# Expert router logits from rows that are not yet normalised, and gamma and beta applied later, in a two-layer graph and expert kernel

## Chip, cores and metric

The kernel runs on one core of one Trainium2 chip. The metric is the device time of one execution in microseconds (us). Five engines work side by side, each with its own instruction stream: TensorE (PE, with its weight loads shown as PEld), VectorE (DVE), ScalarE (ACT), GpSimd (POOL) and SyncE (SP), which here only issues DMAs. They wait for each other through semaphores.

## The reference, cut to what matters

Two layers of graph, mixing and feed-forward blocks run over 6250 rows of 256 numbers. The change concerns the end of the graph block of layer two and the expert block that follows it:

```python
# end of _L1_gnn_ref: batch norm over the rows, then added to x
out = (out - mu) / jnp.sqrt(var + BN_EPS) * gamma + beta
x = x + relu(out) + mix
# _L1_ffn_ref
mu = mean(x, -1); var = mean(square(x - mu), -1)
xn = (x - mu) * rsqrt(var + EPS) * gamma + beta
logits = xn @ Wr + br                       # 8 experts
top_vals, top_idx = top_k(logits, 2); w = softmax(top_vals)
for e in range(8):
    h = gelu(xn @ W1[e] + b1[e]); y_e = h @ W2[e] + b2[e]
    y = y + y_e * w_full[..., e]
return x + y
```

## The kernel before, in words

The rows lie in SBUF as 50 tiles of 125 rows (partitions) by 256 columns, in `R`; `XT` is a second buffer of that size, which each section uses anew. The program is a row of sections; between two of them stands a barrier of all engines.

The section that begins at line 2062 (the statistics section) ends the graph block. VectorE and ScalarE take the lengths of rows, TensorE sums rows (L2155) and squares (L2161), and then VectorE alone runs three operations over five tiles at a time, ten times over (L2130 to L2132, `WIDE = 5`): multiply, add beta, and relu plus the addition to `R`. Each waits for the one before through `ch.step`. TensorE and ScalarE have nothing to do meanwhile.

After a barrier the expert section begins (L2178). Its first part (`c1`) does this:

- SyncE's queue: four small loads, then the weights of eight experts (16 DMAs of 512 KB, L1311), their biases (L2252, L1307), and then, tile by tile as they become ready, two DMAs per tile that store the normalised rows to the HBM buffer `moe_rows` (L2257, 100 DMAs, 112 and 13 rows each).
- VectorE: `bn_stats` of 50 tiles (L176), mean and reciprocal deviation (`finish_stats_dve`, ScalarE takes the root, L204).
- A pipeline over 50 tiles: ScalarE subtracts the mean (`center`, L2377), VectorE multiplies by the reciprocal deviation and gamma (L2274) and adds beta (L2278), TensorE turns the tile (two transposes, L2409), ScalarE copies the turned tile out of PSUM (L2383), TensorE multiplies it by `Wr` (L2401) into one PSUM bank of logits.
- VectorE: bias (L2292), rank of the eight logits (L2299, L2300), place of each row in its expert's list (to L2323), the picks (L2327 to L2330) and numbers (to L2341). ScalarE's exponential (L2392) is asked for after the ranks and waited for at L2333.
- VectorE waits until all 100 stores have landed (`x_out`), because the next operations overwrite `XT`, where the normalised rows lie: ten batches of one-hot rows (L2347, L2350), which TensorE multiplies (L2424) to invert the list of places.

The second part (`c2`, L2430 on) runs 56 windows of 256 gathered rows. A window is: gather by GpSimd from `moe_rows` (L2459), four transposes (L2539), one copy of the turned rows to SBUF by ScalarE (L2513), 8 products with `W1` (L2551), four Gelu (L2523), 8 products with `W2` (L2562), addition of the bias (L2498), scatter (L2467). TensorE's order is: first product of window t, transposes of t+1, second product of t-1. The last part adds the results to the rows.

Of the kernel before, what the change touches and what calls it, by code (L numbers as in the profile page):

```python
# [12 lines left out]
F32 = mybir.dt.float32  # L13
# [88 lines left out]
def program(nc, a, out):  # L102
# [59 lines left out]
    pair_code = sbuf(top, "pair_code", [1, NW2], I32)  # L162
# [118 lines left out]
    def pairs_dve(dve, ch, tools, cum_at, first2, signs):  # L281
# [37 lines left out]
        ch.step(dve.tensor_scalar(pair_code[:], row[:, 0:NW2], float(OF_GROUP), None, ALU.add))  # L319
# [1742 lines left out]
    with s56, ExitStack() as ctx:  # L2062
# [9 lines left out]
        sm = sbuf(ctx, "s_sm", [P, 2 * NT])  # L2072
        s_row = psum(ctx, "s_row", 1)
        s_mean = psum(ctx, "s_mean", 1)
        s_var = psum(ctx, "s_var", 1)
        s_in, ss_done, moments, ss_whole, length_ready, unit_ready, summed, mu_ready, mu_given, c_ready, sq_ready, sq_used, var_ready2, sd_ready2 = (
# [9 lines left out]

        @block.sync
        def _(sp):
            for dst, name in ((gm, "gamma"), (bt, "beta")):
                sp.dma_start(dst[:], bcast_rows(a["L1_gnn_" + name], P)).then_inc(s_in, 16)  # L2090

        @block.vector
        def _(dve):
# [17 lines left out]
            dve.wait_ge(unit_ready, 1)  # L2111
            dve.wait_ge(summed, 1)
# [13 lines left out]
            WIDE = 5  # L2126
            every_tile = lambda x: x[:].unsqueeze(1).to_broadcast([P, WIDE, D])
            for i in range(NT // WIDE):
                o, r = (x[0:P, i * WIDE * TS:(i + 1) * WIDE * TS].rearrange("p (w d) -> p w d", w=WIDE) for x in (agg, R))
                ch.step(dve.tensor_tensor(o, o, every_tile(gv), ALU.mult))  # L2130
                ch.step(dve.tensor_tensor(o, o, every_tile(bt), ALU.add))
                ch.step(dve.scalar_tensor_tensor(out=r, in0=o, scalar=0.0, in1=r, op0=ALU.max, op1=ALU.add))  # L2132

        @block.scalar
        def _(act):
# [13 lines left out]
            act.activation(gv[:], gv[:], ACT.Sqrt).then_inc(sd_ready2, 1)  # L2149

        @block.tensor
        def _(pe):
# [6 lines left out]
            for t in range(NT):  # L2159
                pe.wait_ge(sq_ready, t + 1)  # L2160
                pe.matmul(s_var[0:P, 0, 0:D], ones[0:P, 0:P], sq_of(t), start=(t == 0), stop=(t == NT - 1), skip_group_check=True).then_inc(sq_used, 1)  # L2161

# [15 lines left out]
    with ExitStack() as ctx:  # L2178
# [11 lines left out]
        e_in, w_in = sem("e_in"), sem("e_w_in")  # L2190

        with ExitStack() as c1:
            wr = sbuf(c1, "e_wr", [128, 2 * KE])
            br = sbuf(c1, "e_br", [P, KE])
            gm = sbuf(c1, "e_gm", [P, D])
            bt = sbuf(c1, "e_bt", [P, D])
            xs = sbuf(c1, "e_xs", [128, 2 * TS])
            minus_mean = sbuf(c1, "e_minus_mean", [P, NT])
            lg = sbuf(c1, "e_lg", [P, NT * KE])
# [18 lines left out]
            ptr = psum(c1, "e_ptr", 2)  # L2218
            pl = psum(c1, "e_pl", 1)
            pn = psum(c1, "e_pn", 1)  # L2220
            pinv = psum(c1, "e_pinv", 1)
            xc_ready, x_scaled, xn_ready, xt_ready, xs_ready, lg_ready, exp_asked, exp_given, n_asked, n_given, tables, x_out, inv_ready, hots_ready, hots_used = (
                sem("e_" + s) for s in ("xc_ready", "x_scaled", "xn_ready", "xt_ready", "xs_ready", "lg_ready", "exp_asked", "exp_given",
                                        "n_asked", "n_given", "tables", "x_out", "inv_ready", "hots_ready", "hots_used"))
            minus_ready = sem("e_minus_ready")
            BATCH, PLACES = 10, 5
            ONE = BATCH * (128 + NHI)
# [17 lines left out]
            def _(sp):  # L2245
                for dst, v in ((gm, "gamma"), (bt, "beta"), (br, "br")):
                    sp.dma_start(dst[:], bcast_rows(a["L1_ffn_" + v], P)).then_inc(e_in, 16)
                load_rows(sp, wr[:], a["L1_ffn_Wr"]).then_inc(e_in, 16)
# [9 lines left out]
                sp.wait_ge(w_in, 16 * (2 * KE + 2))  # L2258
# [7 lines left out]
            def _(dve):  # L2266
                ch = chain("dve", dve)
                layer_stats(dve, ch, Rt)
                dve.tensor_scalar(minus_mean[:], mean[:], -1.0, None, ALU.mult).then_inc(minus_ready, 1)
                dve.wait_ge(e_in, 64)  # L2270

                def scale(t):
                    dve.wait_ge(xc_ready, t + 1)
                    dve.scalar_tensor_tensor(out=kept(t), in0=kept(t), scalar=rstd[:, t:t + 1], in1=gm[:], op0=ALU.mult, op1=ALU.mult).then_inc(x_scaled, 1)  # L2274

                def shift(t):
                    dve.wait_ge(x_scaled, t + 1)
                    dve.tensor_tensor(kept(t), kept(t), bt[:], ALU.add).then_inc(xn_ready, 1)  # L2278

                scale(0)  # L2280
                for t in range(1, NT):
                    scale(t)
                    shift(t - 1)
                shift(NT - 1)
# [3 lines left out]
                l3 = lg[:].rearrange("p (t e) -> p t e", e=KE)  # L2288
                r3 = rank[:].rearrange("p (t e) -> p t e", e=KE)
                ch.step(dve.memset(rank[:], 0.0))  # L2290
                dve.wait_ge(lg_ready, NT)
                ch.step(dve.tensor_tensor(l3, pl[0:P, 0, 0:NT * KE].rearrange("p (t e) -> p t e", e=KE),  # L2292
                                          br[:].unsqueeze(1).to_broadcast([P, NT, KE]), ALU.add))

# [38 lines left out]
                ch.step(dve.tensor_tensor(lg[:], lg[:], prod[:], ALU.mult))  # L2333
# [34 lines left out]
                for k in range(2):  # L2368
                    pick(k, lg[:], share[:])

            @block.scalar
            def _(act):
                finish_stats_act(act)
                act.wait_ge(minus_ready, 1)

                def center(t):
                    act.activation(kept(t), Rt(t), ACT.Identity, bias=minus_mean[:, t:t + 1]).then_inc(xc_ready, 1)  # L2377

                def store_xs(t):
                    act.wait_ge(xt_ready, t + 1)  # L2380
                    if t >= 2:
                        act.wait_ge(lg_ready, t - 1)
                    act.copy(xs[:, t % 2 * TS:t % 2 * TS + 2 * P], ptr[:, t % 2, 0:2 * P]).then_inc(xs_ready, 1)  # L2383

                for t in range(3):
                    center(t)
                for t in range(NT):
                    if t + 3 < NT:
                        center(t + 3)
                    store_xs(t)  # L2390
                act.wait_ge(exp_asked, 1)
                act.activation(lg[:], lg[:], ACT.Exp).then_inc(exp_given, 1)  # L2392

            @block.tensor
            def _(pe):
                pe.wait_ge(e_in, 64)

                def route(t):
                    pe.wait_ge(xs_ready, t + 1)
                    for k in range(2):  # L2400
                        mm = pe.matmul(pl[0:P, 0, t * KE:(t + 1) * KE], xs[:, t % 2 * TS + k * P:t % 2 * TS + (k + 1) * P], wr[:, k * KE:(k + 1) * KE], start=(k == 0), stop=(k == 1))  # L2401
                    mm.then_inc(lg_ready, 1)

                def transpose_x(t):
                    pe.wait_ge(xn_ready, t + 1)
# [232 lines left out]
```

## Time and profile before

| | us |
|---|---|
| median of 3 runs | 7127.7 (7125.2 to 7127.88) |
| the profiled execution's own time | 7166.21 |
| its span | 7164.4 |
| statistics section | 6414.2 to 6525.3 |
| expert section, first part | 6527.4 to 6678.4 |
| expert section, 56 windows | 6679.6 to about 7104 |

The profile is of one execution, so its times are compared with each other and a difference is then carried to the median. In the rows, times are us from the start of the span; an entry of a timeline gives start, duration, engine, line, operation, output<-input, and in brackets the idle time before it with what ended it. "SPq" is the time that SyncE's queue takes to issue DMAs. "PEclk" is the granted TensorE clock: 0.50 is 1.2 GHz, 1.00 is 2.4 GHz.

### The profile page before, as it was taken

Reading aid. Unit: us, or ns where it says so; the run is one execution under the profiler, and the core shown is the slowest. Engines: PE = TensorE matmul, PEld = TensorE weight load, DVE = VectorE, ACT = ScalarE, POOL = GpSimd, SP = SyncE. Lnnn points to the kernel's source line nnn. Section 1 sums busy time; section 2 is a strip of 40 time slices with the busy share of each in tenths; the row PEclk is TensorE's granted clock in tenths of the full one; section 3 lists DMA queues with packets and bytes.
Section 4 is the critical chain, followed back from the end, with each engine's and each line's share of the span. In section 5 each row is a group of like instructions: output and inputs, shape, how many; then the busy total and the mean of one; then the engine's idle time right before and its main releaser. Section 6 shows DMA issues by size and latency. Waiting matters only on the chain. (4 is left out here: it accounts for less than half of the span.)

```text
span 7164.4 us, 61702 instructions
## 1 busy us (share of the span) xinstructions
PE 3695.2 (52%) x15976; PEld 2712.3 (38%) x15976; DVE 3422.6 (48%) x6515; ACT 750.9 (10%) x1759; POOL 3454.9 (48%) x3683
## 2 busy tenths in 40 slices
PE   0001111111112649599899756666655555554896
PEld 0000000000000226499778633443443444434785
DVE  9843222222223984788853345555533333338413
ACT  8000000000000043100032200000000000003231
POOL 2767777677676000001501266666666666640353
PEclk9999999999999999799999877777777777775998
DMA  4333333333332000188700233333333333322124
GB/s 109 97 94 92 95 93 94 95 91 96 93 94 74 0 2 1 38 298 286 262 16 1 80 87 89 90 89 89 88 90 86 90 88 89 87 69 91 48 73 152
DMA packets 571660, 662.39 MB, mean 92 GB/s; under 512 B 196222, under 2 KB 429752, under 8 KB 571090
## 3 DMA queue, kind: packets, MB, share of 16 engines
q0 software_dynamic: 140640, 350.92, 16.3%
q1 hardware_dynamic: 293468, 198.84, 9.7%
q10 hardware_dynamic: 137238, 108.92, 5.1%
q8 instruction: 140, 2.29, 0.1%
q14 instruction: 174, 1.43, 0.1%
HBM read 518.73 MB, written 139.66 MB: 92 GB/s over the span
## 5 line engine op out<-in xcount | busy, mean ns | idle before, releaser
L1782 POOL DMA_INDIRECT rows<-projected_rows,pw_in x1564 | 1498.7, 958 | 914.2 <-issue 445.6
L2041 PE MATMUL pg<-rows,hot 128*125 x3328 | 1113.7, 480 | 942.0 <-DVE agg L1794 396.2
L706 POOL DMA_INDIRECT rows_by_src_a<-ring,pos_src x1216 | 1188.1, 977 | 482.2 <-issue 476.1
L1057 PE MATMUL pqkv<-hots 128*126 128x450 bf16 x1042 | 458.8, 595 | 1507.8 <-issue 1031.9
L2041 PEld LDWEIGHTS pg<-rows,hot 128*125 128x125 f32 x3328 | 731.9, 235 | 1310.2 <-issue 1201.8
L1794 DVE TENSOR_TENSOR agg<-agg,pg 125x256 f32 x832 | 346.8, 417 | 1223.2 <-remote 826.0
L1057 PEld LDWEIGHTS pqkv<-hots 128*126 128x126 bf16 x1042 | 193.5, 216 | 1773.8 <-issue 1122.4
L732 DVE TENSOR_TENSOR hots<-pctx,src_low 128x1800 bf16<-128x1800 f32 x131 | 264.7, 2021 | 965.8 <-remote 867.0
L1206 POOL DMA_INDIRECT z_rows<-in_L_gnn_z_in,z_idx x50 | 70.6, 1412 | 1105.4 <-ACTq L1166 1063.7
L1868 DVE SCALAR_TENSOR_TENSOR hot<-pw_in,m_block_first,g_numbers 128x250 f32<-128x250 f32 x832 | 392.4, 472 | 118.9 <-issue 91.9
L732 DVE TENSOR_TENSOR hots<-pctx,XT 128x1800 bf16<-128x1800 f32 x131 | 263.2, 2009 | 314.5 <-remote 198.0
L706 POOL DMA_INDIRECT rows_by_src_b<-ring,pos_src x347 | 335.8, 968 | 141.9 <-issue 140.4
L1152 PE MATMUL pqkv<-hots,XT 128*128 128x125 f32 x3024 | 340.7, 276 | 83.3 <-DVE hots L951 83.3
L1152 PEld LDWEIGHTS pqkv<-hots,XT 128*128 128x128 f32 x3024 | 340.5, 193 | 83.7 <-DVE hots L951 83.7
L951 DVE SCALAR_TENSOR_TENSOR hots<-XT,win_base,iota_f 128x750 f32<-128x750 f32 x252 | 250.4, 994 | 6.0 <-DMA XT<-rows_by_src_a 5.6
L204 ACT ACT_TABLE_LOAD x3 | 3.8, 1283 | 2336.4 <-DMA degree_counts<-hots 2336.4
L2551 PE MATMUL e_ph<-XT 128*128 128x256 f32 x896 | 205.6, 383 | 1.5 <-ACT XT L2513 0.8
L2498 DVE TENSOR_TENSOR XT<-e_py,e_b 128x256 f32<-128x256 f32 x112 | 47.5, 425 | 326.1 <-PE e_py L2562 324.6
L2562 PE MATMUL e_py<-e_w,XT 128*128 x896 | 202.5, 379 | 0.0
L2459 POOL DMA_INDIRECT XT<-moe_rows,e_row_from x112 | 108.4, 968 | 185.4 <-SPq L2431 151.6
L2467 POOL DMA_INDIRECT moe_results<-XT,e_row_to x112 | 120.0, 1072 | 160.5 <-DVE XT L2498 154.6
L1280 PE MATMUL pw<-hot,win 128*128 128x125 f32 x1344 | 167.9, 282 | 34.4 <-DVE XT L1223 18.6
(476 smaller groups left out, 5924.5 us busy)
## 6 DMA issues: line engine op xcount, KB each, us to landing
ring<-in_edge_attr SPq DMA_DIRECT2D x142, 704.0 KB
XT<-rows_by_src_a ACTq DMA_DIRECT2D x252, 387.0 KB, 3.9
win<-rows_by_src_b SPq DMA_DIRECT2D x112, 387.0 KB
rows<-projected_rows,pw_in POOLq DMA_INDIRECT x1564
rows_by_src_a<-ring,pos_src POOLq DMA_INDIRECT x1216
XT<-moe_results SPq DMA_DIRECT2D x25, 448.0 KB
e_w<-in_L_ffn_W SPq DMA_DIRECT2D x16, 512.0 KB
R<-in_x SPq DMA_DIRECT2D x1, 5600.0 KB
```

Of the source, the lines that this page charges most:

```text
L706: pool.indirect_dma_start(rows_a_d if c < CA else rows_b_d, bass.IndirectOffsetOnAxis(ap=pos_src[:, c:c + 1].bitcast(U32), axis=0), ring4[ ...
L732: dve.tensor_tensor(hots[:, o:o + width * LOW].rearrange("p (c n) -> p c n", c=width), numbers[:, 0:LOW].unsqueeze(1).to_broadcast([Q, wid ...
L951: dve.scalar_tensor_tensor(out=a_hot(g).rearrange("p (r n) -> p r n", r=R1), in0=keys.unsqueeze(2).to_broadcast([128, R1, P]), scalar=win1 ...
L1057: mm = pe.matmul(pqkv[0:ABREAST * HI, which, 0:ABREAST * LOW], hots[:, o + LO + j * HI:o + LO + (j + ABREAST) * HI], hots[:, o + j * LOW:o ...
L1152: mm = pe.matmul(pqkv[:, g % 4, 0:P], a_win(g)[:, r * (ED + 1):r * (ED + 1) + ED], a_hot(g)[:, r * P:(r + 1) * P], start=(r == 0), stop=(r ...
L1280: mm = pe.matmul(pw[:, s % 4, 0:P], win[:, s * RC + r * (ED + 1):s * RC + r * (ED + 1) + ED], hot[:, ((s % 4) * R1 + r) * P:((s % 4) * R1 ...
L1782: pool.indirect_dma_start(rows[:, (2 * (g % RU) + r) * D:(2 * (g % RU) + r + 1) * D], None, proj_d, bass.IndirectOffsetOnAxis(ap=pairs_of( ...
L1794: dve.tensor_tensor(tile, tile, pg[0:P, bank, 0:D], ALU.add).then_inc(acc_done, 1)
L1868: dve.scalar_tensor_tensor(out=hot[:, (s % 4) * 2 * P:(s % 4 + 1) * 2 * P].rearrange("p (r n) -> p r n", r=2), in0=keys.unsqueeze(2).to_br ...
L2041: mm = pe.matmul(pg[0:P, s % 4, 0:D], hot[:, ((s % 4) * 2 + r) * P:((s % 4) * 2 + r + 1) * P], rows[:, bass.ds(place_of(codes[g]) % RU * ( ...
L2551: mm = pe.matmul(ph[:, m, 0:MW], w1s[:, (2 * (t % 2) + k) * EXP_H + m * 128:(2 * (t % 2) + k) * EXP_H + (m + 1) * 128], xT[:, (2 * (t % 2) ...
L2562: mm = pe.matmul(py[:, v, 0:D], hT[:, (t % 2 * NH + m) * MW + v * 128:(t % 2 * NH + m) * MW + (v + 1) * 128], w2[:, bass.ds((e * NH + m) * ...
```

## The change

- The router moves into the statistics section. As soon as a group of five tiles of `R` is final (semaphore `r_ready`), TensorE turns tiles two by two (four transposes, `turn`), ScalarE copies 500 columns at once out of PSUM, and TensorE multiplies the un-normalised turned rows by `wg` = gamma x `Wr` (`route`, two pairs behind). The mean and the deviation are applied afterwards to the 125x400 logits, with two sums of `Wr` columns that TensorE makes (`s_pc`).
- `layer_stats` moves to the end of the statistics section, in front of the barrier; ScalarE's root for it follows the 25 copies.
- In the expert section the pipeline over tiles is gone. ScalarE writes (x - mean) / deviation in one operation per tile, 50 in a row. Gamma and beta are applied in the windows, where the turned rows are copied: two Identity activations of 256 columns with a scale and a bias per partition take the place of one copy of 512.
- The loads of gamma, beta, `br` and `Wr` move to the statistics section; gamma and beta are loaded a second time as columns behind the expert biases.
- The wait for all stores is split into five (`x_out[0..4]`, ten tiles each), one in front of each of the first five batches of one-hot rows.
- The logits use the room of a table that is no longer needed (`pair_code` grows from one partition to 128).

```diff
@@ statistics section
+            dve.wait_ge(router_in, 64)
+            for k in range(2):
+                half = slice(k * KE, (k + 1) * KE)
+                dve.tensor_scalar(wg[:, half], wr[:, half], gmc[:, k:k + 1], None, ALU.mult).then_inc(router_ready, 1)
+                dve.tensor_scalar(wb[:, half], wr[:, half], btc[:, k:k + 1], None, ALU.mult).then_inc(router_ready, 1)
             dve.wait_ge(summed, 1)
...
-                ch.step(dve.scalar_tensor_tensor(out=r, in0=o, scalar=0.0, in1=r, op0=ALU.max, op1=ALU.add))
+                dve.scalar_tensor_tensor(out=r, in0=o, scalar=0.0, in1=r, op0=ALU.max, op1=ALU.add).then_inc(r_ready, 1)
+            dve.wait_ge(r_ready, NT // WIDE)
+            layer_stats(dve, ch, Rt)
...
+            dve.wait_ge(router_sums, 1)
+            ch.step(dve.tensor_tensor(br[:], br[:], s_pc[0:P, 0, KE:2 * KE], ALU.add))
+            ch.step(dve.tensor_tensor(l3, of_tile(mean), of_expert(s_pc[0:P, 0, 0:KE]), ALU.mult))
+            dve.wait_ge(raw_ready, PAIRS)
+            ch.step(dve.tensor_tensor(l3, s_pl[0:P, 0, 0:NT * KE].rearrange("p (t e) -> p t e", e=KE), l3, ALU.subtract))
+            ch.step(dve.tensor_tensor(l3, l3, of_tile(rstd), ALU.mult))
+            ch.step(dve.tensor_tensor(l3, l3, of_expert(br[:]), ALU.add))
+            ch.step(dve.scalar_tensor_tensor(out=mean[:], in0=mean[:], scalar=-1.0, in1=rstd[:], op0=ALU.mult, op1=ALU.mult))
...
+            for j in range(PAIRS):
+                act.wait_ge(x_turned, j + 1)
+                if j >= TURNED:
+                    act.wait_ge(raw_ready, j - TURNED + 1)
+                act.copy(turned(j), s_pt[:, j % BANKS, 0:4 * P]).then_inc(x_stored, 1)
+            finish_stats_act(act)
...
+            def turn(j):
+                pe.wait_ge(r_ready, (2 * j + 1) // WIDE + 1)
+                if j >= BANKS:
+                    pe.wait_ge(x_stored, j - BANKS + 1)
+                for v in range(2):
+                    for k in range(2):
+                        mm = pe.transpose(s_pt[:, j % BANKS, (2 * v + k) * P:(2 * v + k + 1) * P], Rt(2 * j + v)[:, k * 128:(k + 1) * 128], ident[0:P, 0:P])
+                mm.then_inc(x_turned, 1)
+            def route(j):
+                pe.wait_ge(x_stored, j + 1)
+                for v in range(2):
+                    t = 2 * j + v
+                    for k in range(2):
+                        mm = pe.matmul(s_pl[0:P, 0, t * KE:(t + 1) * KE], turned(j)[:, (2 * v + k) * P:(2 * v + k + 1) * P], wg[:, k * KE:(k + 1) * KE], start=(k == 0), stop=(k == 1))
+                mm.then_inc(raw_ready, 1)
+            for j in range(PAIRS):
+                turn(j)
+                if j >= LAG:
+                    route(j - LAG)
@@ expert section
+                load_cols(sp, gmc[:], a["L1_ffn_gamma"], 2).then_inc(w_in, 16)
+                load_cols(sp, btc[:], a["L1_ffn_beta"], 2).then_inc(w_in, 16)
                 for t in range(NT):
                     sp.wait_ge(xn_ready, t + 1)
                     for lo, hi in EVEN_ROWS:
-                        sp.dma_start(moe_x_d[t * P + lo:t * P + hi, :], kept(t)[lo:hi]).then_inc(x_out, 16)
+                        sp.dma_start(moe_x_d[t * P + lo:t * P + hi, :], kept(t)[lo:hi]).then_inc(x_out[t * PLACES // NT], 16)
...
-                dve.wait_ge(x_out, 32 * NT)
                 for n in range(NT * 2 // BATCH):
-                    if n >= PLACES:
+                    if n < PLACES:
+                        dve.wait_ge(x_out[n], 32 * (NT // PLACES))
+                    else:
                         dve.wait_ge(hots_used, n - PLACES + 1)
...
+                    act.activation(kept(t), Rt(t), ACT.Identity, bias=mean[:, t:t + 1], scale=rstd[:, t:t + 1]).then_inc(xn_ready, 1)
@@ windows
-                    act.copy(xT[:, t % 2 * 2 * MW:(t % 2 + 1) * 2 * MW], pt[:, t % 2, :]).then_inc(xT_copied, 1)
+                    for k in range(2):
+                        act.activation(xT[:, (2 * (t % 2) + k) * MW:(2 * (t % 2) + k + 1) * MW], pt[:, t % 2, k * MW:(k + 1) * MW], ACT.Identity,
+                                       bias=btc[:, k:k + 1], scale=gmc[:, k:k + 1]).then_inc(xT_copied, 1)
```

## Rows read from the trace of the kernel before

**Rows 1.** The chain of waits, its first piece: start us, us, what.

```profile
7106.30 0.06 issue
```

**Rows 2.** Timeline of VectorE, 6452 to 6546 us.

```profile
6452.17 0.41 DVE L2113 TENSOR_SCALAR s_mu<-s_row 1x256 f32<-1x256 f32 x1 [23.64 <-PE s_row L2155]
...
6479.53 1.49 DVE L2130 TENSOR_TENSOR agg<-agg,s_gv 125x1280 f32<-125x1280 f32 x1
...
6523.77 1.49 DVE L2132 SCALAR_TENSOR_TENSOR R<-agg,R 125x1280 f32<-125x1280 f32 x1
6527.43 2.71 DVE L176 BATCH_NORM_STATS2 stats<-R 125x6 f32<-125x256 f32 x8 [2.17 <-PEq L114]
...
6546.23 0.47 DVE L199 RECIPROCAL rstd<-rstd 125x50 f32<-125x50 f32 x1 [0.31 <-ACT rstd L204]
```

**Rows 3.** Windows: stretch, PE, PEld, DVE, ACT, POOL busy, PEclk, DMA share, GB/s.

```profile
6480.00:6484.00 4.00, 0.00 (x0) 0.00 (x0) 3.93 (x3) 0.00 (x0) 0.00 (x0) 0.50 0.00 0
...
6570.00:6580.00 10.00, 10.00 (x55) 10.00 (x54) 7.10 (x18) 6.90 (x18) 0.00 (x0) 0.50 0.52 151
...
6640.00:6644.00 4.00, 4.00 (x33) 3.97 (x32) 4.00 (x12) 0.00 (x0) 0.00 (x0) 0.96 0.00 0
```

**Rows 4.** Groups by line, 6200 to 7164 us: busy us, mean ns, idle before.

```profile
L2401 PE MATMUL e_pl<-e_wr,e_xs 128*125 128x8 f32 x200 | 42.6, 324 | 0.0
L2409 PE MATMUL e_ptr<-ident,XT 125*128 125x125 f32 x100 | 33.0, 432 | 72.7 <-DVE XT L2278 72.7
L2377 ACT ACTIVATE XT<-R,e_minus_mean 125x256 f32<-125x256 f32 x50 | 25.2, 509 | 0.8 <-DVE e_minus_mean L2269 0.8
```

**Rows 5.** SyncE's queue, 6529 to 6580 us: timeline.

```profile
6529.20 18.48 SPq L1311 DMA_DIRECT2D e_w<-in_L_ffn_W  x16
...
6550.02 0.43 SPq L1307 DMA_DIRECT2D e_b<-in_L_ffn_b  x1
6569.68 10.29 SPq L2257 DMA_DIRECT2D moe_rows<-XT  x24
```

**Rows 6.** The stores' line: durations ns (min/median/max), first and last start us.

```profile
L2257 SPq DMA_DIRECT2D moe_rows<-XT x100: 303/400/8795, 6550.5 to 6604.0; - x100
```

**Rows 7.** DMA rate in 40 slices of 6602 to 6640 us, GB/s.

```profile
GB/s 121 76 172 63 1 0 0 9 0 0 0 0 0 0 0 0 0 0 0 0 0 0 0 0 0 0 0 0 0 0 0 0 0 0 0 0 0 0 0 0
```

**Rows 8.** Timeline of VectorE, 6607 to 6671 us.

```profile
6607.37 0.57 DVE L2292 TENSOR_TENSOR e_lg<-e_pl,e_br 125x400 f32<-125x400 f32 x1 [3.28 <-PE e_pl L2401]
6607.98 0.52 DVE L2299 TENSOR_TENSOR e_prod<-e_lg 125x350 f32<-125x350 f32 x1
...
6626.61 0.57 DVE L2333 TENSOR_TENSOR e_lg<-e_lg,e_prod 125x400 f32<-125x400 f32 x1
...
6632.14 1.33 DVE L2347 TENSOR_TENSOR XT<-iota_f,e_hi 125x1120 f32<-125x1120 f32 x1
...
6647.34 1.32 DVE L2347 TENSOR_TENSOR XT<-iota_f,e_hi 125x1120 f32<-125x1120 f32 x1
...
6670.13 0.61 DVE L2353 TENSOR_TENSOR e_cmp<-iota_f,e_e 125x448 f32<-125x448 f32 x1
```

**Rows 9.** Timeline of TensorE: the first three batches of one-hot rows.

```profile
6633.78 10.37 PE L2424 MATMUL e_pinv<-XT 125*128 125x112 f32 x60 [12.00 <-DVE XT L2350]
```

**Rows 10.** Timeline of TensorE and ScalarE: one window of the experts.

```profile
6700.83 3.62 PE L2551 MATMUL e_ph<-XT 128*128 128x256 f32 x16
...
6704.28 0.60 PE L2539 MATMUL e_pt<-ident,XT 128*128 128x128 f32 x4
...
6704.96 0.58 ACT L2513 COPY XT<-e_pt 128x512 f32<-128x512 f32 x1
...
6708.18 3.62 PE L2551 MATMUL e_ph<-XT 128*128 128x256 f32 x16
```

**Rows 11.** Timeline of ScalarE: the first window's load of a table, and a Gelu.

```profile
6687.79 1.28 ACT L2523 ACT_TABLE_LOAD   x1 [2.31 <-issue]
...
6704.59 0.47 ACT L2523 ACTIVATE XT<-e_ph,e_b 128x256 f32<-128x256 f32 x1 [0.39 <-issue]
```

More of the change, by code:

```diff
@@ L318, in pairs_dve @@
         ch.step(dve.scalar_tensor_tensor(out=row[:, 0:NW2], in0=of_pair, scalar=float(OF_PLACE), in1=row[:, 0:NW2], op0=ALU.mult, op1=ALU.add))
-        ch.step(dve.tensor_scalar(pair_code[:], row[:, 0:NW2], float(OF_GROUP), None, ALU.add))
+        ch.step(dve.tensor_scalar(pair_code, row[:, 0:NW2], float(OF_GROUP), None, ALU.add))
         for q, bank in ((0, 3), (1, 0)):
@@ L2072, in program @@
         sm = sbuf(ctx, "s_sm", [P, 2 * NT])
+        KE, PAIRS, LAG = EXPERTS, NT // 2, 2
+        TURNED, BANKS = 4, 3
+        wr = sbuf(ctx, "s_wr", [128, 2 * KE])
+        wg = sbuf(ctx, "s_wg", [128, 2 * KE])
+        wb = sbuf(ctx, "s_wb", [128, 2 * KE])
+        gmc = sbuf(ctx, "s_gmc", [128, 2])
+        btc = sbuf(ctx, "s_btc", [128, 2])
+        br = sbuf(ctx, "s_br", [P, KE])
         s_row = psum(ctx, "s_row", 1)
@@ L2161, in _ @@
                 pe.matmul(s_var[0:P, 0, 0:D], ones[0:P, 0:P], sq_of(t), start=(t == 0), stop=(t == NT - 1), skip_group_check=True).then_inc(sq_used, 1)
+            pe.wait_ge(router_ready, 4)
+            for c, w in enumerate((wg, wb)):
+                for k in range(2):
+                    mm = pe.matmul(s_pc[0:P, 0, c * KE:(c + 1) * KE], ones[:, 0:P], w[:, k * KE:(k + 1) * KE], start=(k == 0), stop=(k == 1))
+            mm.then_inc(router_sums, 1)
+            def turn(j):
[17 more added lines that the diff above has]
+                    route(j - LAG)
+            for j in range(PAIRS - LAG, PAIRS):
+                route(j)
     end_section()
@@ L2267, in _ @@
                 ch = chain("dve", dve)
[L2268 to L2284, printed above, removed]
                 dve.wait_ge(tables, 2)
@@ L2368, in _ @@
                 for k in range(2):
-                    pick(k, lg[:], share[:])
+                    pick(k, lg, share[:])
             @block.scalar
             def _(act):
[L2373 to L2386, printed above, removed]
                 for t in range(NT):
-                    if t + 3 < NT:
-                        center(t + 3)
-                    store_xs(t)
+                    act.activation(kept(t), Rt(t), ACT.Identity, bias=mean[:, t:t + 1], scale=rstd[:, t:t + 1]).then_inc(xn_ready, 1)
                 act.wait_ge(exp_asked, 1)
-                act.activation(lg[:], lg[:], ACT.Exp).then_inc(exp_given, 1)
+                act.activation(lg, lg, ACT.Exp).then_inc(exp_given, 1)
             @block.tensor
             def _(pe):
[L2396 to L2405, printed above, removed]
-                    if t >= 2:
-                        pe.wait_ge(xs_ready, t - 1)
-                    for k in range(2):
-                        mm = pe.transpose(ptr[:, t % 2, k * P:(k + 1) * P], kept(t)[:, k * 128:(k + 1) * 128], ident[0:P, 0:P])
-                    mm.then_inc(xt_ready, 1)
-                for t in range(NT):
-                    transpose_x(t)
-                    if t:
-                        route(t - 1)
-                route(NT - 1)
                 pe.wait_ge(n_asked, 1)
```

61 lines of the change are left out of this document (33 added, 28 removed).

## The prediction

> **What bounds the kernel now.** The chain of waits comes first and is of little use: its first piece starts at 7106.3 us [rows 1], in the very last part, so it says nothing of the 150 us in question. The barriers between sections make that harmless: whatever engine ends a section last sets when the next starts. So I read timelines from barrier to barrier. Six facts:
>
> - In the statistics section VectorE runs thirty wide operations alone from 6479.5 to 6525.3 us [rows 2]: 45.7 us, 1.52 each. TensorE is idle there, its clock at the lower level, 1.2 GHz [rows 3].
> - After a gap of 2.2 us at the barrier, VectorE takes the row statistics from 6527.4 to 6546.7: 19.3 us [rows 2].
> - Then comes the pipeline over tiles, until the logits are whole at 6607.4 [rows 8]: 60.7 us. TensorE fills it: busy 10.00 of 10 us, at 1.2 GHz [rows 3]. It has 300 instructions (100 for turning, 200 for routing) [rows 4]. 55 of them in 10 us [rows 3] are 0.18 us each, 1.09 a tile; from the whole, 60.7 less 2.9 for the first tile's way in and the last one's out, I get 57.8 us for 50 tiles, 0.193 each, and use that.
> - SyncE's queue sends the weights from 6529.2. The first store of normalised rows is stuck for 8.79 us behind them, from 6550.5 to 6559.3 [rows 6]. From there stores go out at the queue's own pace: 24 in 10.29 us, 0.43 each [rows 5], with the DMA engines half busy (0.52) [rows 3]. The bytes stop at about 6606 [rows 7], so that VectorE, at 6632.1, waits for no store [rows 8]. Here the stores are hidden.
> - From the logits to the batches VectorE needs 24.2 us (6607.98 to 6632.14), and ten batches take 38.0 to 6670.13 [rows 8], 3.80 each. TensorE needs 10.37 us for three batches, with the clock still low for most of them [rows 9]: it keeps up.
> - In the expert windows TensorE is the bound: 7.35 us from one start of the first product to the next [rows 10].
>
> **The change part by part.** All sums are against the profiled execution (span 7164.4, own time 7166.2). It lies 38.5 above the median 7127.7; the difference, not the level, is carried over.
>
> 1. *Routing beside the wide operations.* Cost on TensorE: the same 300 instructions, 57.8 us at 1.2 GHz. I take that clock because the row of the lone wide operations shows 0.50 at the start and the row of the same instructions shows 0.50 through 10 us of full work [rows 3]. Groups of five tiles come every 4.57 us (three wide operations), the first at 6484.1, the second at 6488.7. Pair 2 (tiles 4 and 5) needs the second group and stands in front of the first routing, so TensorE does two turnings (4 x 0.19 each, 1.5 us) and waits. From 6488.7 it has 56.3 us left, more per group (5.8) than the supply takes, so it never waits again: it ends at 6545.0. Lower bound: the rate at 2.4 GHz, 33 instructions in 4.00 us [rows 3], 0.12 each, 36 us for 300; then the supply decides and TensorE is done soon after 6525. ScalarE: 25 copies of 500 columns at about 0.58 (the 512-column copy [rows 10]), 14.5 us, hidden beside TensorE; the root stands behind the last of them, which is released about three routings (8 x 0.19 each) before 6545.0, at 6541, and VectorE asks for it at 6543.
>
> The Trainium skill ("TensorE: Matmul & The Clock Gate", the Transpose section) says that transposes do not engage the full clock, as they don't count as busy work in the same way; the trace agrees as far as it goes, a mixed run of transposes and 8-column products stayed at 0.50 [rows 3]. That rule alone would leave the products free to raise it; then the lower bound above applies and the sum changes by 0.5 us.
>
> 2. *VectorE's end of that section.* The third operation of each group no longer waits; I take 1 us for ten (nothing to 1.5). Statistics then begin at 6524.3, and take 19.3: 6543.6. Bias sum and mean product: two operations, at most 0.57 each [rows 8], 0.8 in all: 6544.4. It then waits for TensorE until 6545.1, a wait new in this place, with everything behind it queued. Three operations of 0.57+0.04 and a small one: 6547.2. So the barrier moves from 6525.3 to 6547.2, and the expert section's start from 6527.4 to 6549.3: 21.9 later. The four small products with gamma and beta are in the 23.64 us in which VectorE waits for the sum of rows [rows 2], their loads having gone out 14 us before; they cost nothing, and with no cover at most 4 x 0.57. The eight extra column-sum instructions of TensorE lie in front of the first tile and cost nothing.
>
> 3. *VectorE in the expert section.* Casts and clearing, 1.3; to the exponential 18.6 (6607.98 to 6626.61 [rows 8]): 6569.3. ScalarE's fifty operations with scale and bias: 0.51 each in the form with one operand, less where they overlap, I take 0.40 to 0.51 [rows 4], 20 to 25 us, ending 6570 to 6575; table 1.28 [rows 11] and exponential 0.5: 6572 to 6577. Then 5.5 to the batches: VectorE would be ready at 6577 to 6582.
>
> The Trainium skill ("ScalarE: Activation LUTs", What ACT_TABLE_LOAD costs) adds about 93 ns for each per-partition scale or bias. By that, an estimate, the fifty operations take nearer 25 us and a window's two copies about 1.04 in place of 0.58. The row of the one-operand form, 509 ns for 256 columns [rows 4], fits its formula (493); no row has both operands. Either way the sum stands, as the next step shows.
>
> 4. *SyncE's queue: what is late next.* The weights used to start at 6529.2, 17 us before the statistics were done; now they start after the barrier, at 6549.3, with nothing before them. 30.1 us on (6529.2 to 6559.3 [rows 5, 6]) the queue is free for stores: 6579.4; with the two column loads (0.43 each, the form of the bias [rows 5]) 6580.3. Stores are all ready by then, and go out at 0.42 to 0.43: 99 more take 42 us, so the last starts at 6622.0. It lands 2 to 2.5 us on (6604.0, the last start before [rows 6], to 6606 [rows 7]): 6624.3. Batch n waits for stores of ten tiles, landing every 8.4 us: 6590.7, 6599.1, 6607.5, 6615.9, 6624.3. VectorE's batch takes 3.80, so it waits in front of each of the five. From the last wait there are six batches left: 22.8 (6647.34 to 6670.13 [rows 8]). End: 6647.1 in place of 6670.1, 23.0 earlier. So the hidden stores become the bound; what was to be gained beyond that (VectorE alone would be through at 6582 + 38 = 6620) is lost in the queue.
>
> 5. *Windows.* Two activations (0.47 each as the Gelu, overlapping [rows 11]) in place of a copy of 0.58. They can start at 6705.0 and are wanted at 6708.2 [rows 10]: a slack of 2.6 behind the old copy, and they add 0.3 to 0.4. Hidden, but for the first two windows, where no second product covers them: 0.8 in all. With the cover gone it would be 56 x 0.4 = 22 us.
>
> Sum: 23.0 - 0.8 = 22.2. Span 7142.2; own time 7144.0; median 7127.7 - 22.2 = **7105.5**.
>
> **Rivals.**
>
> - *A, the queue is quicker than read.* VectorE alone then sets the end: 6582 + 38 = 6620, 50 less 0.8: 7078. Against it: the 30 us of weights still stand in front, and the shortest of 100 issues took 0.303 [rows 6]; it needs shorter weights and faster stores at once. A halfway case, 0.35 each, is 7 us better: 7098.
> - *B, the queue or the routing is slower than read.* The mean over all stores before was 0.54 (6550.5 to 6604.0 for 99 [rows 6], waits included); at that pace +12: 7117. Or TensorE waits for PSUM or for copies at each pair, 0.4 us x 25 = 10: 7116. For it: LAG of two pairs and three banks are new. Against: 24 unpaced stores at 0.43, and a pair gives ScalarE 2.3 us for a copy of 0.58.
> - *C, slower: tables in the windows.* If Identity with a scale is not in the Gelu's table, ScalarE loads one in front of each pair of copies. The first window shows the price of a switch, 2.31 idle and 1.28 of load [rows 11]. From the last Gelu's end, 6705.06 [rows 11], that is 3.6 + 1.0: 6709.6, 1.4 late in each of 55 windows: +78, net 7183. It decides once the switch costs over 2.2. Against: the fifty Identity operations, with Copies between them and a Root before, had 0.8 us of idle time in all in front of them [rows 4], no room for one load.
> - *D, the section order eats it.* If stores only land all together late (the weights and stores share engines and drain behind each other), the last lands at 6647 and nothing is left: 7127. For that the pitch would be 0.65 us. Against: the share of 0.52 once the weights are through [rows 3].
>
> **How the numbers follow.** Forecast 0.64 (own range 7099 to 7112), A 0.10, B 0.13, C 0.07, D 0.06. The range takes in A's halfway case and B: 7093 to 7117; outside are C, D and the far end of A. A difference of 0.2% (14.3 us) is about what a measurement tells from none; so faster means under 7113.4. Faster: forecast, A and a part of B, 0.78; same: most of B and D, 0.14; slower: C and a little of D, 0.08.
>
> **What would show it.** Right, if the profile after shows: turning and routing from 6484 to about 6545 with the clock at 0.50; row statistics right behind the last wide operation; the expert section starting near 6549; the first store stuck until about 6580 and a last one near 6622; VectorE idle in front of L2347 five times, put down to DMA, about 8 us ahead of the first and 4.6 ahead of the others; L2353 near 6647; windows at 7.35 us. Wrong, if VectorE never waits for stores (A), if the section starts later than 6553 or stores are 0.5 apart (B), if ScalarE has more than four table loads at the end (C), or if an earlier section, which the change leaves alone, moves.

## The result and the profile after

The changed kernel takes 7102.7 us (median of 7 runs, 7099.05 to 7105.54) beside 7126.19 before (7 runs): a ratio of 0.9967, 95% interval 0.9958 to 0.9976. That is 23.5 us faster on the medians (0.33%), the interval reaching from 17 to 30; 22.2 was forecast.

| | before | after |
|---|---|---|
| profiled execution, own time | 7166.21 | 7103.84 |
| its span | 7164.4 | 7102.0 |
| first wide operation at | 6479.5 | 6440.9 |
| from there to the first operation behind the batches | 190.6 | 166.4 |
| from there to the end of the span | 684.9 | 661.1 |

The two spans are 62.4 us apart, and 38.6 of that lie in front of the first wide operation, in work that the change leaves alone. That part differs from chip to chip. In the experiments with the changed kernel below, which leave the code in front of it alone, the first wide operation stands at 6434.3 to 6441.6 us on two chips and at 6468.4 to 6472.4 on the third, and the kernel before took 7127.5 and 7128.5 us at the median on the first two and 7159.1 on the third. So the traces are compared by the distance from the first wide operation (L2130 before, L2158 in the changed kernel), which is written here as a number alone. By that the change gains 684.9 - 661.1 = 23.8, which agrees with the medians. Two traces whose code is the same up to the end of the batches still end them 1.1 apart (166.4 here, 167.5 under "The plain copy"), so smaller differences are read only from distances inside one engine's timeline.

VectorE of the changed kernel, timeline. L2170 is the wait for the last sums of the router, L2381 the wait for the exponential, L2396 a batch of one-hot rows:

```profile
6440.94 1.49 DVE L2158 TENSOR_TENSOR agg<-agg,s_gv 125x1280 f32<-125x1280 f32 x1
...
6484.09 1.49 DVE L2160 SCALAR_TENSOR_TENSOR R<-agg,R 125x1280 f32<-125x1280 f32 x1
6485.61 16.43 DVE L178 BATCH_NORM_STATS2 stats<-R 125x6 f32<-125x256 f32 x50
...
6504.97 0.47 DVE L201 RECIPROCAL rstd<-rstd 125x50 f32<-125x50 f32 x1 [0.85 <-ACT rstd L206]
...
6509.13 0.57 DVE L2170 TENSOR_TENSOR table_room<-s_pl,table_room 125x400 f32<-125x400 f32 x1 [2.90 <-PE s_pl L2229]
...
6540.01 0.58 DVE L2381 TENSOR_TENSOR table_room<-table_room,e_prod 125x400 f32<-125x400 f32 x1 [6.36 <-ACT table_room L2425]
...
6551.06 1.32 DVE L2396 TENSOR_TENSOR XT<-iota_f,e_hi 125x1120 f32<-125x1120 f32 x1 [5.55 <-DMA moe_rows<-XT]
...
6559.55 1.32 DVE L2396 TENSOR_TENSOR XT<-iota_f,e_hi 125x1120 f32<-125x1120 f32 x1 [4.60 <-DMA moe_rows<-XT]
...
6584.59 1.33 DVE L2396 TENSOR_TENSOR XT<-iota_f,e_hi 125x1120 f32<-125x1120 f32 x1 [4.43 <-DMA moe_rows<-XT]
...
6607.38 0.63 DVE L2402 TENSOR_TENSOR e_cmp<-iota_f,e_e 125x448 f32<-125x448 f32 x1
```

The row statistics now follow the last wide operation with no barrier between. The idle times in brackets are the new picture: nothing stood in front of the batches before [rows 8], and now five of them wait, by 5.55 and then four times by about 4.5 us, each for a DMA that stores rows. The last of these waits ends at 143.7, and the end follows it by 22.8, the six batches that are left.

SyncE's queue of the changed kernel in the expert section, the counterpart of [rows 5]:

```profile
6513.36 16.03 SPq L1313 DMA_DIRECT2D e_w<-in_L_ffn_W  x16
6529.43 1.84 SPq L2319 DMA_DIRECT2D e_b<-in_L_ffn_b  x1
6531.31 0.44 SPq L1309 DMA_DIRECT2D e_b<-in_L_ffn_b  x1
6531.79 9.05 SPq L1309 DMA_DIRECT2D e_gmc<-in_L_ffn_gamma  x1
6540.89 0.47 SPq L1309 DMA_DIRECT2D e_btc<-in_L_ffn_beta  x1
6541.40 42.02 SPq L2326 DMA_DIRECT2D moe_rows<-XT  x100
```

The DMA that is stuck behind the weights for 9 us is now the column load of gamma, not the first store. The 100 stores leave in one piece of 42.02 us with no wait in it: the queue is their limit.

TensorE of the changed kernel, timeline: the start of the routing and one pair in its steady part, then the windows row (columns as in [rows 3]):

```profile
6445.54 1.93 PE L2221 MATMUL s_pt<-ident,R 125*128 125x125 f32 x8 [7.16 <-DVE R L2160]
6449.99 1.10 PE L2221 MATMUL s_pt<-ident,R 125*128 125x125 f32 x4 [2.53 <-DVE R L2160]
...
6479.84 1.69 PE L2229 MATMUL s_pl<-s_wg,XT 128*125 128x8 f32 x8
6481.39 1.07 PE L2221 MATMUL s_pt<-ident,R 125*128 125x125 f32 x4
6482.25 1.70 PE L2229 MATMUL s_pl<-s_wg,XT 128*125 128x8 f32 x8
```

```profile
6460.00:6480.00 20.00, 20.00 (x102) 20.00 (x100) 19.66 (x15) 4.60 (x8) 0.00 (x0) 0.50 0.00 0
```

After the first group it waits once, for the second group of tiles (2.53 us), and is then full, at 1.2 GHz, as forecast; a pair takes 2.41 us.

### The profile page after: what moved, and what is told of

It is laid out like the page before. It is cut to its first block and busy times, and to the rows that moved or that the text cites. A ratio compares the mean times of both kernels' runs of the same rounds, so it can differ in the third digit from the quotient of the medians.

```text
span 7102.0 us, 61605 instructions
## 1 busy us (share of the span) xinstructions
PE 3702.1 (52%) x15984; PEld 2719.3 (38%) x15984; DVE 3381.3 (48%) x6423; ACT 775.8 (11%) x1790; POOL 3452.9 (49%) x3683
## 5 line engine op out<-in xcount | busy, mean ns | idle before, releaser
L708 POOL DMA_INDIRECT rows_by_src_b<-ring,pos_src x347 | 335.7, 968 | 142.1 <-issue 140.1
L2565 PEld LDWEIGHTS e_ph<-XT 128*128 128x128 f32 x896 | 171.3, 191 | 26.5 <-issue 1.6
```

Source lines behind the costliest of these rows:

```text
L708: pool.indirect_dma_start(rows_a_d if c < CA else rows_b_d, bass.IndirectOffsetOnAxis(ap=pos_src[:, c:c + 1].bitcast(U32), axis=0), ring4[ ...
L2565: mm = pe.matmul(ph[:, m, 0:MW], w1s[:, (2 * (t % 2) + k) * EXP_H + m * 128:(2 * (t % 2) + k) * EXP_H + (m + 1) * 128], xT[:, (2 * (t % 2) ...
```

## Experiments

All times with "before" in them are of runs on the same chip as the experiment. Lines are quoted from each kernel's own trace. The plain copy, the two single changes of TensorE's order and the small loads were timed once each, so only their traces are read.

### One wait for all stores

```diff
-                    if n < PLACES:
-                        dve.wait_ge(x_out[n], 32 * (NT // PLACES))
-                    else:
+                    if n == 0:
+                        for u in range(PLACES):
+                            dve.wait_ge(x_out[u], 32 * (NT // PLACES))
+                    if n >= PLACES:
```

> The changed kernel with the wait for the stores undone to one wait in front of all ten batches. Places are counted from the first wide operation (L2130 before, L2158 after) to the first operation behind the batches (L2353 before, L2402 after): 190.6 us before, 166.4 in the changed kernel. Theory (the stores set the end): the last store lands 143.6 after the first wide operation as in the changed kernel, and all ten batches (38.0) follow it: 181.6, 15.2 later; whole kernel about 9 us faster than before. Rival (VectorE or anything but the stores sets the end): unchanged, 166.4, whole kernel 23 faster than before.

```profile
6585.62 1.33 DVE L2397 TENSOR_TENSOR XT<-iota_f,e_hi 125x1120 f32<-125x1120 f32 x1 [39.41 <-DMA moe_rows<-XT]
...
6623.62 0.63 DVE L2403 TENSOR_TENSOR e_cmp<-iota_f,e_e 125x448 f32<-125x448 f32 x1
```

The first wide operation stood at 6441.6, so the batches begin at 144.0 and end at 182.0, where 143.6 and 181.6 were expected. The kernel is at 7119.15 beside 7127.52, ratio 0.9985 (0.9976 to 0.9995): 8.4 faster than before, where 9 was expected. VectorE sat idle for 39.4 us. Of the 24.2 us by which the batches end earlier, 15.5 come from splitting this wait; the whole move of the router, with its wait undivided, is worth only the other 8.6. Without the move the split would have nothing to give, since no batch waited for a store before [rows 8].

### The stores in front of the weights

The loop of stores moves to the front of SyncE's queue; nothing else changes.

```diff
+                for t in range(NT):
+                    sp.wait_ge(xn_ready, t + 1)
+                    for lo, hi in EVEN_ROWS:
+                        sp.dma_start(moe_x_d[t * P + lo:t * P + hi, :], kept(t)[lo:hi]).then_inc(x_out[t * PLACES // NT], 16)
                 for e in range(KE):
                     load_rows(sp, w1[:, e * 2 * EXP_H:(e + 1) * 2 * EXP_H], a["L1_ffn_W1"][e]).then_inc(w_in, 16)
...
-                for t in range(NT):
...
```

> The changed kernel with the 100 stores in front of the weights in SyncE's queue. Theory (stores are late only because they stand behind 28 us of weights): VectorE starts its batches as soon as it has its numbers, 104.6 us after the first wide operation, and never waits for a store: 104.6 + 38.0 = 142.6 in place of 166.4; the weights go out from about 116 and are in by about 146, before the windows begin at about 156; whole kernel 24 faster than the changed one, 47 faster than before. Rival (the stores' own pace or the DMA engines set the end, wherever they stand): 160 or more. Rival (the windows wait for the weights): the gain is lost in front of the first window.

```profile
6512.57 42.97 SPq L2319 DMA_DIRECT2D moe_rows<-XT  x100
6555.58 16.80 SPq L1313 DMA_DIRECT2D e_w<-in_L_ffn_W  x16
```

```profile
6544.10 1.33 DVE L2396 TENSOR_TENSOR XT<-iota_f,e_hi 125x1120 f32<-125x1120 f32 x1
...
6582.10 0.64 DVE L2402 TENSOR_TENSOR e_cmp<-iota_f,e_e 125x448 f32<-125x448 f32 x1
```

With the first wide operation at 6439.5, the batches begin at 104.6 with no wait in front of any, and end at 142.6: both to the tenth. The kernel takes 7080.32 us beside 7127.52 (0.9931, 0.9914 to 0.9947), 47.2 faster than before. The first product of the windows follows the batches by 15.9 here as in the changed kernel, so the windows don't wait for the later weights. The stores themselves are as slow as they were (42.97 for 100). It was only their place in the queue that cost.

The same edit in the kernel before the change:

> The kernel before the change with one edit: the 100 stores in front of the weights in SyncE's queue. Theory (before the change the stores end long before VectorE wants their room, so their place is free): from the first wide operation to the first one behind the batches 190.6 us, as before; whole kernel the same within 0.1%. Rival (the stores' place in the queue was already costing something before the change): up to 24 us faster, as the same edit gave in the changed kernel.

From the first wide operation to the first one behind the batches it took 190.7 (6469.67 to 6660.34), and 7158.08 us beside 7159.1 (1.0002, 0.9992 to 1.0011). The order of the queue was free before the change. The change made it expensive.

### Two tiles to a store

```diff
-                for t in range(NT):
-                    sp.wait_ge(xn_ready, t + 1)
+                for t in range(0, NT, 2):
+                    sp.wait_ge(xn_ready, t + 2)
+                    both = XT[0:P, t * TS:(t + 2) * TS].rearrange("p (t d) -> p t d", t=2)
                     for lo, hi in EVEN_ROWS:
-                        sp.dma_start(moe_x_d[t * P + lo:t * P + hi, :], kept(t)[lo:hi]).then_inc(x_out[t * PLACES // NT], 16)
+                        sp.dma_start(by_pair[lo:hi, t:t + 2, :], both[lo:hi]).then_inc(x_out[t * PLACES // NT], 16)
```

> The changed kernel with two tiles to a store: 50 DMAs of twice the bytes in place of 100. Theory (the queue pays per DMA issued, 0.42 us, whatever the bytes): stores take 21 in place of 42, the last lands 124 after the first wide operation, six batches follow: 147, whole kernel 19 faster than the changed one. Rival (the DMA engines' bytes set the pace): issues 0.84 apart, 166.4 as in the changed kernel.

```profile
6535.59 23.89 SPq L2328 DMA_DIRECT2D moe_rows<-XT  x50
```

```profile
L2328 SPq DMA_DIRECT2D moe_rows<-XT x50: 305/437/838, 6535.6 to 6559.0; - x50
```

```profile
6536.00:6559.00 23.00, 11.25 (x62) 10.72 (x63) 17.37 (x49) 0.00 (x0) 0.00 (x0) 0.65 0.87 257
```

Fifty stores took 23.9 us and the median issue 0.44, as for half the bytes (0.40 [rows 6]). So most issues cost the same whatever their bytes. The expectation was 2.4 short: the batches ended at 149.4, not 147, because fifty stores took 23.9 and not 21. A few issues took up to 0.84. The windows row (share of the DMA engines 0.87, 257 GB/s, beside 0.51 and 147 GB/s in the changed kernel) makes it likely that DMA engines near full held them up; this was not tried alone. The kernel takes 7089.98 us beside 7127.52 (0.9944, 0.9927 to 0.9961), 37.5 faster than before and so 14 faster than the changed kernel, where 19 was expected.

### The plain copy in the windows

```diff
-                    for k in range(2):
-                        act.activation(xT[...], pt[:, t % 2, k * MW:(k + 1) * MW], ACT.Identity,
-                                       bias=btc[:, k:k + 1], scale=gmc[:, k:k + 1]).then_inc(xT_copied, 1)
+                    act.copy(xT[:, t % 2 * 2 * MW:(t % 2 + 1) * 2 * MW], pt[:, t % 2, :]).then_inc(xT_copied, 2)
```

> The changed kernel with the one copy of 512 columns in the windows as before; gamma and beta are left out of the experts' rows (the router keeps them). Theory (the second activation is hidden beside the second product): windows start 7.35 apart as in both kernels, and only the first two windows gain 0.4 each. Rival (each window pays for it): 0.44 less in each of 56 windows, 25 in all.

TensorE in this kernel (the second window's first product, then a steady pair), the second window's first product in the changed kernel, and ScalarE's two activations there in a steady window:

```profile
6625.11 3.69 PE L2563 MATMUL e_ph<-XT 128*128 128x256 f32 x16 [0.78 <-DVE XT L2500]
...
6632.53 3.62 PE L2563 MATMUL e_ph<-XT 128*128 128x256 f32 x16
...
6639.88 3.62 PE L2563 MATMUL e_ph<-XT 128*128 128x256 f32 x16
```

```profile
6630.38 3.69 PE L2565 MATMUL e_ph<-XT 128*128 128x256 f32 x16 [1.18 <-DVE XT L2500]
...
6641.93 1.01 ACT L2526 ACTIVATE XT<-e_pt,e_btc,e_gmc 128x256 f32<-128x256 f32 x2
```

The windows stand 7.35 apart, exactly as in the kernel before [rows 10] and in the changed one. The first product of all comes 15.5 us behind the first operation after the batches, against 15.9 in the changed kernel: 0.4. In front of the second window's first product TensorE is idle 0.78 in place of 1.18: another 0.4. So the second activation costs 0.8 in the first two windows, as expected, and nothing in the windows after them.

### TensorE's order: alternating by tile

In the changed kernel TensorE turns a pair (four transposes) and routes another (eight product instructions). Here it does two and four, tile by tile.

```diff
             for j in range(PAIRS):
-                turn(j)
-                if j >= LAG:
-                    route(j - LAG)
+                for v in range(2):
+                    turn(j, v)
+                    if j >= LAG:
+                        route(j - LAG, v)
```

> The changed kernel with the order on TensorE as it was: two transposes, then four products of the tile two pairs back, in place of four and eight. A pair takes 2.413 us in the changed kernel and took 2.31 (two tiles of 1.155) before. Theory (grouping four and eight loses overlap at TensorE, since a switch from products to transposes is where time is saved): 2.31 a pair again, VectorE gets the last sums 65.8 us after the first wide operation in place of 68.2. Rival (the wide operations beside it, or the wider copies of ScalarE, slow TensorE): 2.41 a pair and 68.2. The whole then moves by the same 2.4 or by nothing.

```profile
6494.72 0.66 PE L2221 MATMUL s_pt<-ident,R 125*128 125x125 f32 x2
6495.17 0.85 PE L2230 MATMUL s_pl<-s_wg,XT 128*125 128x8 f32 x4
6495.87 0.66 PE L2221 MATMUL s_pt<-ident,R 125*128 125x125 f32 x2
```

A tile takes 1.155 us again, a pair 2.31. The last sums are there at 65.75, where 65.8 was expected; the wide operations beside it and ScalarE's wider copies cost TensorE nothing. The end of the batches came at 164.7: 1.8 of the 2.4 arrived, since the stretch of the weights was 0.4 longer in this run.

### TensorE's order: a lag of one pair

```diff
-        KE, PAIRS, LAG = EXPERTS, NT // 2, 2
+        KE, PAIRS, LAG = EXPERTS, NT // 2, 1
```

> The changed kernel with the routing one pair behind the turning in place of two. Theory (TensorE sets the end of the statistics section, and its 2.5 us of waiting for the second group of tiles counts in full): one routing of 1.5 us falls into that wait, the last sums come at 66.7 after the first wide operation in place of 68.2, the expert section and the end of the batches 1.5 earlier (165.0 in place of 166.4). Rival (a lag of one makes TensorE wait for each copy): 0.3 or more longer for each of 25 pairs, so 75 or later.

```profile
6481.46 1.10 PE L2221 MATMUL s_pt<-ident,R 125*128 125x125 f32 x4 [0.85 <-DVE R L2160]
```

The wait for the second group shrinks from 2.53 to 0.85, the routing of pair 0 standing in it. The last sums come at 66.5 (66.7 expected), and a pair still takes 2.41: a lag of one costs nothing. The batches end at 164.3 where 165.0 was expected; the stretch of the weights, 26.8 in this trace beside 27.5, makes up that difference.

### The four small loads back in front

```diff
+                for dst, v in ((gm2, "gamma"), (bt2, "beta"), (br2, "br")):
+                    sp.dma_start(dst[:], bcast_rows(a["L1_ffn_" + v], P)).then_inc(w_in, 16)
+                load_rows(sp, wr2[:], a["L1_ffn_Wr"]).then_inc(w_in, 16)
                 for e in range(KE):
...
```

> The changed kernel with the four small loads (gamma, beta, br, Wr; 0.26 MB) back in front of the weights in SyncE's queue, into tiles that nobody reads. The weights' stretch, from the first weights DMA to the end of the issue stuck behind the last bias, was 30.1 us before and is 27.5 in the changed kernel. Theory (those four loads stood in front of it): 0.26 MB at about 393 GB/s are 0.7, so 28.2, and the other 1.9 come from the tile pipeline that ran beside it; the first store 2.3 later for the 1.6 of issues and 0.7 of bytes. Rival (the small loads cost more than their bytes, being broadcasts and short rows): 30.1.

```profile
6508.24 0.26 SPq L2321 DMA_DIRECT2D e_gm<-in_L_ffn_gamma  x1
...
6510.12 16.86 SPq L1313 DMA_DIRECT2D e_w<-in_L_ffn_W  x16
...
6529.38 8.97 SPq L1309 DMA_DIRECT2D e_gmc<-in_L_ffn_gamma  x1
```

From 6510.12 to 6538.35 are 28.2 us, as expected, and not the rival's 30.1. But the 0.7 of bytes is not shown: six traces in which the weights go out in the same order without the small loads have 26.8 to 28.3 for the same stretch (27.5 in the changed kernel, 28.3 under "The plain copy"). The batches end at 169.1, 2.7 later than in the changed kernel, of which 1.9 are the time to issue the four loads (6508.24 to 6510.12, where 1.6 was taken). What the rest of the 30.1 before was, 1.9 us beside this trace, is not shown; the tile pipeline that then ran beside it is the candidate that is left, and it was not tried alone.

### All that helps

First the stores in front, two tiles each, and the exponential moved up; then the same with both orders of TensorE.

```diff
                 for t in range(NT):
+                    if t == 30:
+                        act.wait_ge(exp_asked, 1)
+                        act.activation(lg, lg, ACT.Exp).then_inc(exp_given, 1)
                     act.activation(kept(t), Rt(t), ACT.Identity, bias=mean[:, t:t + 1], scale=rstd[:, t:t + 1]).then_inc(xn_ready, 1)
-                act.wait_ge(exp_asked, 1)
-                act.activation(lg, lg, ACT.Exp).then_inc(exp_given, 1)
```

> The changed kernel with the stores in front of the weights, two tiles to a store, and ScalarE's exponential after the 30th of its fifty operations in place of after the last. Theory (with the stores out of the way VectorE is next, and it waits only for the exponential, 6.35 us): batches begin 98.2 after the first wide operation (110.1 in the changed kernel, 104.6 with the weights last) and end at 136.2 in place of 166.4; from the first wide operation to the end of the kernel 631 in place of 661; whole kernel 30 faster than the changed one and 54 (0.76%) faster than before. Rival (one of the next limits, stores or weights, takes the gain back): 142 or later.

The batches run from 98.3 to 136.3, the end is at 632.3, and the kernel takes 7104.99 us beside 7159.1 (0.9931, 0.9918 to 0.9945): 54.1 faster than before on that chip.

> The stores in front of the weights, two tiles to a store, the exponential after the 30th of fifty operations, and on TensorE both the alternation by tile and a lag of one pair. Theory (TensorE ends the statistics section, so both of its gains count until VectorE's own work is last there): VectorE gets the last sums 64.7 after the first wide operation, its own limit, in place of 68.2; batches end 3.4 earlier than with the stores, pairs and exponential alone, at 132.9 in place of 136.3; whole kernel 57 (0.8%) faster than before. Rival (the two TensorE gains are one and the same, or another wait takes their place): 134 or later.

```profile
6500.72 0.57 DVE L2170 TENSOR_TENSOR table_room<-s_pl,table_room 125x400 f32<-125x400 f32 x1
...
6530.83 1.33 DVE L2402 TENSOR_TENSOR XT<-iota_f,e_hi 125x1120 f32<-125x1120 f32 x1
...
6568.83 0.63 DVE L2408 TENSOR_TENSOR e_cmp<-iota_f,e_e 125x448 f32<-125x448 f32 x1
```

With the first wide operation at 6435.9, the last sums are taken at 64.8 with no wait in front, and the batches end at 132.9, as expected. From the wide operations to the end of the batches VectorE has no long wait left but the barrier. The kernel takes 7065.73 us beside 7128.5: ratio 0.9912 (0.9898 to 0.9925), 63 us on the medians where 57 was expected. The traces show 55.4 from the first wide operation on (684.9 to 629.5), and the interval (53 to 73) takes in both.

## Why the prediction was right, step by step

The forecast, 7105.5, and its mechanism held: the routing goes beside the wide operations, the barrier moves, and then the stores, hidden before, set the end. The terms, all counted from the first wide operation:

| step | forecast | measured |
|---|---|---|
| 1. TensorE's last sums ready (VectorE takes them) | 65.5 (65.6) | 68.2 |
| 2. row statistics begin | 44.8 | 44.7 |
| 2. reciprocal deviation done | 64.1 | 64.5 |
| 2. expert section starts | 69.8 | 72.4 |
| 3. VectorE's numbers ready for the batches | 97.5 to 102.5 | 104.6 |
| 4. stretch of the weights with the column loads | 31.0 | 28.0 |
| 4. first store, last store starts | 100.8, 142.5 | 100.5, 142.1 |
| 4. last wait of VectorE ends | 144.8 | 143.7 |
| 4. batches end | 167.6 | 166.4 |
| 5. loss in the windows, from the first transposes to the last product | 0.8 | -0.25 |

- *Step 1, mechanism right, a term 2.4 short.* The clock (0.50), the wait for the second group and the bound by TensorE are as forecast. The pace was taken as 2.31 a pair from the old pipeline; it is 2.41. The step "the same 300 instructions, 57.8 us" failed in that the same instructions in another order are not the same time. The alternating kernel shows it: cut as in the old order, the instructions take the old pace again. The wait at L2170, forecast as 0.7, is 2.90.
- *Step 2, right.* The third operation, no longer waited for, gained 0.12 per group (a group of three starts 4.46 after the last in place of 4.57), 1.1 for the nine steps where 1.0 was taken for ten. Its end was late only by step 1, and by the root that waited 0.85 for ScalarE's last copy. The small products cost nothing, as said.
- *Step 3, near, and hidden as said.* ScalarE's fifty operations took 24.67 us, at the upper end of the 20 to 25. Here the prediction overlooked a row: it says that no row has both operands, but the first layer of the same kernel has fifty such operations (L1000, 585 to 600 ns). The Trainium skill ("ScalarE: Activation LUTs", What ACT_TABLE_LOAD costs) adds about 93 ns for each per-partition operand, and the estimate from it was nearer 25. The trace agrees: 24.67 for fifty here, and 1.01 for the two copies of a window, where 1.04 was estimated. VectorE's readiness at 104.6 is 2.1 past the upper end, by step 1's delay.
- *Step 4, right by a compensation in part.* The section started 2.6 later and the weights took 3.0 less, so the first store came within 0.3 of the forecast. Of the 3.0, about 0.4 are the columns' issues. The other 2.6 are open: they hold whatever the small loads cost, which the prediction named as gone but left in the 30.1 (0.7 by their bytes, an estimate that no run resolves: the stretch differs by 1.5 from trace to trace). The pace of the stores (42.02 for 100, where 42 for 99 was taken) and the tail of six batches are as forecast. That the stores are the bound is shown three ways: undoing the split costs what it should, moving them frees 23.8, and the same move is worth nothing before the change.
- *Step 5, mechanism right, the measured sum by luck.* Hidden in 54 windows; the windows stand 7.35 apart in both kernels. The first and the second window each lose 0.4, as said. But the first product took 5.48 in place of 6.61, a spread that traces with the same windows show too (see below), so the whole stretch from the first transposes to the last product came out 0.25 shorter (416.9 to 416.7). In the last part of the kernel, which the change leaves alone, 0.6 were lost (63.7 to 64.3). So 24.2 at the end of the batches became 23.8 at the end of the kernel, where 23.0 and 22.2 were forecast.

The rivals. *A* (VectorE alone sets the end) is refuted for this kernel by the five waits, and true for the one with the stores in front: 142.6. *B* (routing slower) was true in its direction, at 0.1 a pair and not 0.4; the waits for PSUM or for copies that it named do not exist (TensorE is busy 20.00 of 20 us), and even a lag of one is free. *C*: there is one table load in the windows, as before, and the plain copy shows nothing to be gained behind the second. Its price of a switch, 2.31 idle and 1.28 of load, was read too high: the trace of the changed kernel puts the same 2.31 down to the wait for the first product, and the table load in front of the exponential costs 1.28 with no idle time before it. At that price a switch stays under the 2.2 from which *C* would decide. *D*: the stores' pace is 0.42 with the DMA engines half busy (0.51 over 6552 to 6560), not 0.65. So the gain that is missing (48 to 50 us were there for VectorE alone) is in the queue: at the end of the batches one move of the queue brings out another 23.8, and all the edits together 33.5, with the exponential and TensorE's order in it.

The lines for *C*, from ScalarE's timeline of the changed kernel, the exponential's load and the first window's:

```profile
6538.07 1.28 ACT L2425 ACT_TABLE_LOAD   x1
...
6625.45 1.28 ACT L2537 ACT_TABLE_LOAD   x1 [2.31 <-PE e_ph L2565]
```

## What to carry to other kernels

When a section is shortened, look at what it was hiding: here a queue that had 26 us to spare became the bound, and the order in which one engine issues its DMAs (results that someone waits for first, weights for the next part last) was worth as much as the change itself. A wait for a whole buffer should be split along the pieces in which it is overwritten, once the thing waited for is late: the split was worth 15.5 us here. Compare two traces from the last point that both kernels share, not by their spans.

## What the runs showed of the hardware that was not expected

- *Order on TensorE.* At 1.2 GHz, four transposes and eight 8-column product instructions took 2.41 us in two blocks and 2.31 when cut into two and four, four and so on; the eight products hold TensorE for 1.55 us before the next transposes start, and twice four for 1.40, while the transposes take about the same. So the second change from products to transposes saves about 0.1 us net per pair. Why it does was not tried.
- *The first product of the experts.* The same 16 instructions, during which the clock rises (granted 0.50 just before them, 1.00 just after them, 0.67 over them in the changed kernel and 0.55 in the kernel before), took 5.07 to 6.75 us from run to run (5.07, 5.12, 5.48, 5.71, 6.17, 6.21, 6.33, 6.54, 6.61, 6.64, 6.72, 6.75 over the twelve traces). That alone moves a trace by 1.7 us and hides terms of 0.4 in the whole; only the distances inside one engine's timeline show them.
- *The same kernel on different chips.* The kernel before differed by 31.6 us between two chips (7127.5 and 7159.1), and from the first wide operation to the end of the batches two traces of the old section were alike to a tenth (190.6 and 190.7 us). Why the part in front of it differs was not looked into.
